# Self-attention scores of two heads issued as one interleaved group on TensorE

## What was changed

The scores of both heads of a pair are issued together at the start of the odd slot, ahead of the transposes, and the matmuls alternate between the even head (array rows 0 to 63, `sc[0]`) and the odd head (rows 64 to 127, `sc[1]`). In the even slot TensorE issues no scores. On VectorE the maxima of the even head move to the end of its slot and those of the odd head to the beginning of its slot; the order of the rest stays. The orders of ScalarE and GpSimd are not changed.

```diff
         def a_slot_pe(pe, a, h, mode):
+            if new and h % 2 == 1:
+                p = h // 2
+                pe.wait_ge(pj_free, a.uses + p + GIVEN)
+                if old(2):
+                    pe.wait_ge(a_ex, N(2))
+                rows_of = (slice(0, D), slice(D, P))
+                for q in range(2):
+                    qs = slice(q * P, (q + 1) * P)
+                    ks = slice(S, 2 * S)
+                    for n, (st, mv_) in enumerate(((qkh, qkh), (qkh, qkl), (qkl, qkh))):
+                        for j, r in enumerate(rows_of):
+                            last = pe.matmul(sc[j][:, q * S:(q + 1) * S], st[r, p % 2, qs], mv_[r, p % 2, ks],
+                                             start=n == 0, stop=n == 2)
+                            if q == 1 and n == 2:
+                                last.then_inc(a_sc, 1)
             if old(2) and (new or h - 2 < 0):
                 ...                              # transposes of head h-2
-            if new:
-                p, j = h // 2, h % 2
-                pe.wait_ge(pj_free, a.uses + p + GIVEN)
-                if old(2):
-                    pe.wait_ge(a_ex, N(2))
-                r = slice(D * j, D * j + D)
-                for q in range(2):
-                    qs = slice(q * P, (q + 1) * P)
-                    last = mm3(pe, sc[h % 2][:, q * S:(q + 1) * S], ...)
-                last.then_inc(a_sc, 1)
...
         def a_slot_dve(dve, a, h, mode, b):
-            (reciprocal of h-1)
+            if new and h % 2 == 1:
+                take_max()                       # maxima of head h
+            take_recip()                         # head h-1
             ...                                  # splits of projections, residual
-            (maxima of h)
-            (split of the transposed h-2)
-            (output of h-3)
+            take_split()
+            take_out()
+            if new and h % 2 == 0:
+                take_max()
```

More of the change, by code:

```diff
@@ L445, in a_slot_pe @@
                 last.then_inc(a_tp, 1)
-            if new:
-                p, j = h // 2, h % 2
-                pe.wait_ge(pj_free, a.uses + p + GIVEN)
-                if old(2):
-                    pe.wait_ge(a_ex, N(2))
-                r = slice(D * j, D * j + D)
-                for q in range(2):
-                    qs = slice(q * P, (q + 1) * P)
-                    last = mm3(pe, sc[h % 2][:, q * S:(q + 1) * S],
-                               (qkh[r, p % 2, qs], qkl[r, p % 2, qs]),
-                               (qkh[r, p % 2, S:2 * S], qkl[r, p % 2, S:2 * S]), True, True)
-                last.then_inc(a_sc, 1)
             if old(3) and (new or h - 3 < 0):
@@ L541, in a_slot_dve, with take_recip, take_max, take_split @@
             m = h % 2
[L542 to L545, removed]
+            def take_recip():
+                if old(1) and (new or h - 1 < 0):
+                    n = (h - 1) % 2
+                    dve.wait_ge(a_ex, N(1))
+                    dve.reciprocal(rsum[:, n, 0:2], psums[:, n, 0:2]).then_inc(a_rc, 1)
+            def take_max():
+                if new:
+                    dve.wait_ge(a_sc, N(0))
+                    dve.tensor_reduce(nmax[:, m, 0:2], sc[m][:, :].rearrange("p (q k) -> p q k", q=2), AX.X, ALU.max,
+                                      negate=True).then_inc(a_mx, 1)
+                    dve.wait_ge(a_mx, N(0))
+                    dve.tensor_scalar(nbias[:, m, 0:2], nmax[:, m, 0:2], SCALE, None, ALU.mult)\
+                        .then_inc(a_nb, 1)
+            def take_split():
+                if old(2) and (new or h - 2 < 0):
+                    dve.wait_ge(a_ph, N(2))
+                    dve.tensor_tensor(ptl[:, m, :], pt[m][:, :], f(pth[:, m, :]), ALU.subtract)\
+                        .then_inc(a_pl, 1)
+            def take_out():
+                if old(3) and (new or h - 3 < 0):
+                    hh = (h - 3) % H
+                    p, j = hh // 2, hh % 2
+                    dve.wait_ge(a_pc, N(3))
+                    if j == 0 and old(7):
+                        dve.wait_ge(a_ol, a.pairs + (h - 3) // 2 - 1)
+                    r = slice(D * j, D * j + D)
+                    dve.tensor_tensor(otr[r, p % 2, :], pv[0][r, 0:S], part[r, :], ALU.add).then_inc(a_ot, 1)
+            if new and h % 2 == 1:
+                take_max()
+            take_recip()
             if new and h == 0:
```

## What the kernel has to compute

```python
for i in range(DEPTH):                     # 4 layers
    h = _ln(x, ln1_g[i], ln1_b[i])
    q, k, v = jnp.split(h @ w_qkv[i], 3, axis=-1)
    # _mha, for each of 8 items and 16 heads: 256 x 256 scores, contraction 64
    attn = softmax(einsum('bhqd,bhkd->bhqk', q, k) * SCALE)
    out = einsum('bhqk,bhkd->bhqd', attn, v)
    x = out @ w_sa_o[i] + b_sa_o[i] + x
    ...
```

## Where the time went without the edit

| | before |
|---|---|
| time of the three runs | 3798.6, 3803.0, 3821.66 us |
| profiled execution: time, span | 3821.66 us, 3821.6 us |
| TensorE matmuls busy | 3655.3 us, 96% |
| VectorE busy | 2967.5 us, 78% |
| ScalarE busy | 2397.0 us, 63% |
| GpSimd busy | 2159.1 us, 56% |
| chain that ended last | TensorE 78%, VectorE 7%, issue 7%, GpSimd 3%, ScalarE 3% |

### One profiled run, no edit

The page is one execution under the profiler, slowest core; times in us unless marked ns, Lnnn a source line. Parts: engine busy times, 40 slices in busy tenths (PEclk is TensorE's granted clock), DMA queues, the critical chain, the costliest instruction groups (busy, mean ns, idle before and its releaser), DMA issues.

```text
span 3821.6 us, 89401 instructions
## 1 busy us (share of the span) xinstructions
PE 3655.3 (96%) x26618; PEld 3327.7 (87%) x26618; DVE 2967.5 (78%) x7250; ACT 2397.0 (63%) x8054; POOL 2159.1 (56%) x2686
## 2 busy tenths in 40 slices
PE   8999999989999999999999999999999999998898
PEld 7898889988988989988898889989889888998876
DVE  7888878866888868875888868876788886886566
ACT  6666667735666657753666657763666666774454
POOL 6655656656566546655656646656565654665211
PEclk9999989999999979999999989999999997999899
DMA  2000000000000000000000000000100000000100
GB/s 89 11 5 11 12 12 16 11 6 28 12 11 5 11 12 17 16 7 11 29 6 11 11 7 17 16 12 1 34 11 5 11 12 12 16 11 12 62 11 11
DMA packets 20730, 59.81 MB, mean 16 GB/s; under 512 B 3120, under 2 KB 7216, under 8 KB 20528
## 3 DMA queue, kind: packets, MB, share of 16 engines
q1 hardware_dynamic: 18656, 55.75, 4.4%
q10 hardware_dynamic: 1872, 1.62, 0.2%
HBM read 55.26 MB, written 2.10 MB: 15 GB/s over the span
## 4 chain that ended last, share of the span: by engine, by line
PE 78%; DVE 7%; issue 7%; POOL 3%; ACT 3%; DMA 0%; POOLq 0%; DVEq 0%; ACTq 0%; SPq 0%
PE sc L230 9%; PE pj L230 6%; PE pj L232 5%; PE pj L231 5%; PE sc L231 5%; PE sc L232 5%; PE pt L443 5%; PE pv L467 5%; PE po L230 4%; PE po L232 4%; PE po L231 4%; PE pt L720 3%; PE pv L468 3%; PE pv L230 2%; PE pv L231 2%
## 5 line engine op out<-in xcount | busy, mean ns | idle before, releaser
L623 POOL TENSOR_TENSOR prob<-prob,rsum 128x512 f32<-128x512 f32 x512 | 532.5, 1040 | 686.4 <-DVE rsum L545 686.1
L521 ACT ACTIVATE prob<-sc,nbias 128x256 f32<-128x256 f32 x1024 | 476.0, 470 | 192.6 <-DVE nbias L562 186.9
L510 ACT ACTIVATE part<-pv 64x256 f32<-64x256 f32 x512 | 193.5, 378 | 389.5 <-PE pv L468 387.5
L867 POOL TENSOR_TENSOR prob<-prob,rsum 128x308 f32<-128x308 f32 x256 | 179.0, 699 | 449.8 <-DVE rsum L815 449.8
L614 POOL TENSOR_TENSOR otl<-otr,oth 128x256 fp32r<-128x256 f32 x512 | 376.9, 736 | 40.2
L559 DVE TENSOR_REDUCE nmax<-sc 128x2 f32<-128x512 f32 x512 | 352.3, 688 | 53.5 <-PE sc L232 50.8
L566 DVE TENSOR_TENSOR ptl<-pt,pth 128x512 fp32r<-128x512 f32 x512 | 348.9, 681 | 12.0 <-ACT pth L503 11.8
L230 PE MATMUL sc<-qkh 64*128 64x256 f32 x1024 | 339.4, 331 | 15.1 <-issue 14.9
L467 PE MATMUL pv<-pth,vhl 128*128 128x256 f32 x1024 | 320.7, 335 | 19.6 <-DVE otr L575 17.2
L798 ACT ACTIVATE prob<-sc,nbias 128x77 f32<-128x77 f32 x1024 | 318.3, 324 | 27.0 <-DVE nbias L829 21.0
L611 POOL TENSOR_TENSOR oth<-otr,ones 128x256 fp32r<-128x256 f32 x512 | 314.9, 615 | 35.7 <-DVE otr L575 25.9
(11 more groups left out here) (237 smaller groups left out, 13865.3 us busy)
## 6 DMA issues: line engine op xcount, KB each, us to landing
staged<-in_wts SPq DMA_DIRECT2D x83, 512.0 KB, 3.3
landed<-in_wts SPq DMA_DIRECT2D x11, 512.0 KB, 7.0
out_y<-otr SPq DMA_DIRECT2D x8, 256.0 KB, 2.1
xres<-in_x SPq DMA_DIRECT2D x1, 1792.0 KB, 12.8
brow<-in_rows ACTq DMA_DIRECT2D x4, 384.0 KB, 4.4
prob<-in_wts SPq DMA_DIRECT2D x2, 512.0 KB, 3.5
prob<-in_ctx_t SPq DMA_DIRECT2D x1, 312.0 KB, 5.9
brow<-in_ctx_t SPq DMA_DIRECT2D x1, 312.0 KB, 6.9
```

What stands on the lines that cost most here:

```text
L521: last = act.activation(prob[:, m, q * S:(q + 1) * S], sc[m][:, q * S:(q + 1) * S], ACT.Exp, bias=nbias[:, m, q:q + 1], scale=SCALE, accum ...
L623: pool.tensor_tensor(v, v, rsum[:, (h - 1) % 2, 0:2].unsqueeze(2).to_broadcast([P, 2, S]), ALU.mult).then_inc(a_nm, 1)
```

## On the chip

Change in run time: +6.3%.

The changed kernel takes 4055.7 us (median of four runs, 4041.7 to 4059.4), the kernel before 3801.9 us, measured beside it: a ratio of 1.0633, 95% interval 1.0593 to 1.0672, or 254 us more. The two profiled executions, from which all that follows is read, have spans of 3821.6 and 4052.1 us, 230 us apart, since the profiled execution of before is some 20 us longer than the median.

The account below looks back on a forecast made before the run. TensorE was taken to bound the kernel, with the even head's lost slack deciding: pairs go from 6.89 to 7.2 us, about 80 us over 256 pairs, plus perhaps 40 for layer norm and residual, giving 3920 us, 3835 to 4085 in 8 of 10.

Parts of the forecast that it names:

- the sum for halves that do not overlap: Whole kernel: without overlap six score matmuls lengthen the even head's chain by 0.7 us per pair, 180 us in all, about 4090.
- That the two halves of the array work at the same time, likelier than not: Score matmuls on TensorE: six of twelve per pair vanish behind the others, saving another 0.7 us; held likelier than not.
- That the lost lead outweighs the saved work: Each head pair: TensorE stands over 1 us as the even head's slack goes, against 1.08 us saving; 0.75 slower.
- The terms of that 7.2: Pair period in us: 4.5 to transposes, 0.44 for them, about 0.2 split, 1.9 for sixteen matmuls, 0.19 shape switch.
- That the chain through the normalised probabilities sets the period: Even head, scores through normalised probabilities to transposes: 4.5 us of a new 7.2 us pair period, 0.3 more than before.
- about 0.2 us for the split that the value product needs: Between the even head's transposes and its value product: about 0.2 us, one term of the 7.2 us pair.
- That the ordinary pairs lose about 80 us and the layer norm and the residual add perhaps 40: 0.3 us over 256 pairs, about 80 us; items whose VectorE also does layer norm and residual between maxima, perhaps 40.
- its second term: Items whose VectorE also does the layer norm and residual between maxima add perhaps 40 us.
- No term for the clock: TensorE matmuls in sequence were put at 0.12 us each throughout; the forecast names no fall of the clock.

## Afterwards

### Why the time came out at 4056 us, and where the prediction went wrong

The main cause: the change gives TensorE less to do, but lets it begin the even head's scores a slot later, so that the softmax of that head, and the work of ScalarE and VectorE queued behind it, ends after TensorE has run out of other work. Two kernels with the same interleaved matmuls and VectorE's order of before, which differ only in the place of these scores (behind the transposes of the even slot, or ahead of those of the odd slot) and the wait that goes with it, show it: in the odd slot 4160.7 us (one run), in the even slot, where the even head keeps its lead, 3706.0 us. The latter is 350 us less than the changed kernel and 2.7% below the kernel before; a pair then took 6.35 us, where the changed kernel has 7.31 and the kernel before 6.89.

The prediction gave 3920 us, slower, with 3835 to 4085 as its range. The direction and the range held; the size, 117 us forecast against 254 us, did not. That the time lies inside the range is in part luck: its upper end stands beside the sum for halves that do not overlap (about 4090 as written; its own terms give some 4100), and the halves did overlap.

- *That the two halves of the array work at the same time, likelier than not.* Right: twelve score matmuls took 0.91 us from the first to the transposes behind them, where six took 0.90 us before. The Trainium skill says so in "TensorEngine Tiling (Array Packing)", Key Properties: different tiles can load weights and multiply in parallel; the trace agrees. The same section says that a change of tiling mode drains the engine; the trace agrees there too, with 0.31 us for the first matmul of the other shape against 0.12 us in a row.
- *That the lost lead outweighs the saved work.* Right: TensorE stood 0.85 us for the normalised probabilities in each ordinary pair (one at which no layer norm passes), which took 7.31 us instead of 6.89; the forecast was 7.2. The terms of that 7.2 were less good than their sum: 4.5 us from the scores to the transposes were 4.33, and 0.64 us from there to the value product were 0.91.
- *That the chain through the normalised probabilities sets the period.* Only half right. With that chain shortened by 0.75 us an ordinary pair still took 7.31 us, for the next wait, for the output sum on VectorE, took over; the prediction had about 0.2 us for the split that the value product needs and did not follow the queue to its end. With the projection's copy and split moved behind that sum the pair fell to 6.88 us, and only then did the normalised probabilities end last.
- *That the ordinary pairs lose about 80 us and the layer norm and the residual add perhaps 40.* This is the sum that failed, and its second term above all. Between the two profiled executions the self-attention became 226 us longer. At 0.42 us for each of 256 pairs the ordinary loss is 107 us, against 80; what the passing of the layer norm adds to it is the other 119 us or so, an estimate from these rows, against 40. Of the eight distances from pair to pair in an item, the first three lost 49 us over 32 items; the fourth and fifth, where VectorE applies the next item's layer norm, 89 us; and the last three, where the next item's first projection waits for that norm, 87 us. The waits at these places meet with the lost lead, and the half clock falls into them. The kernel with the projection's copy and split moved shows the size of it: its ordinary pair was back at 6.88 us, and it was still 4.3% slower than before (3963.1 us), with 80 and 116 us more at the fourth and the seventh distance.
- *No term for the clock.* The sum reckoned every matmul at 0.12 us. But where the next item's projection waits for the norm, TensorE was granted the 1.2 GHz level in every one of the 32 items: in the one looked at it stood 1.57 us, the clock fell, it stood another 1.27 us, and its matmuls then started 0.21 us apart. Where VectorE applies the norm, the same happened in 20 of 32. With useless matmuls put into the idle time and all waits left as they were, the clock in self-attention went from 0.92 to 0.94 up to 0.99 to 1.00, and the stretches of self-attention became 65 us shorter, though the useless matmuls cost some 19 us themselves; the other 160 us of their loss stayed. The Trainium skill, in "TensorE: Matmul & The Clock Gate", HAM oscillation — how this bites in real kernels, describes a kernel that recurring waits for transfers send back to half clock again and again. The trace agrees that half clock comes behind recurring waits, and shows it behind shorter ones than that kernel's, of at most 1.57 us each in the item looked at; the cost, some 65 of 2026 us, is a smaller share.
- *VectorE's order.* The prediction took it as given. Put into the kernel before by itself it made it 2.1% slower (3893.2 us), and with the scores moved but VectorE's order left as before the kernel took 4160.7 us. It softens the move of the scores, and has no worth without it.

Not settled: how the time outside the self-attention hangs on the change. The code there is the same, but between the profiles it differs by up to 43 us, and TensorE's time at half clock there by up to 124 us. Of the gain of the two runs that shortened a chain (98 and 87 us between profiles), 55 and 62 us lie in the self-attention; how these divide between fewer waits and the clock stays open.

### What to carry to other kernels

When work of a software pipeline is put together for the sake of one engine, count for each item the time from its start to its next use on that engine, and follow both the data and the program order of every engine in between: what is queued behind a late item is late too, needed or not. If the lead shrinks below that time, look for a place that groups the work without shortening the lead; here it was one slot earlier, and turned 6.3% slower into 2.7% faster. Do not take the ordinary pair for all: here the two pairs of each item at which other work passes through the same queues lost more than the other six together. After a wait is found, ask what would end last without it, and look at the granted clock behind it.

### What the runs showed of the hardware that was not expected

In the item shown, waits of at most 1.57 us each went with the 1.2 GHz level: the granted clock was 0.50 from 397.1 to 403.9 us, after a stretch in which TensorE had stood 1.57 and 0.25 us and while it stood another 1.27 us. In an ordinary pair, with 0.85 and 0.25 us of idle time, it was 1.00. Matmuls of no use in the idle time kept it at 0.99 to 1.00. And the two halves of the array, which the forecast only held likelier than not, gave nearly a factor of two: twelve matmuls with their weight loads in 0.91 us, six before in 0.90.
